# Second expert layer: the turns of the next rows and of the results moved between two passes through the width tree

### What does this kernel compute?

```python
def _L1_ffn_ref(x, Wg, W1, b1, W2, b2):
    B, S, D, F, E, K = (2, 1024, 512, 2048, 8, 2)
    ...                                   # xe: (8, 400, 512), the rows routed to each expert, padded with zeros
    h = jax.nn.gelu(jnp.einsum('ecd,edf->ecf', xe, W1) + b1[:, None, :], approximate=False)
    ye = jnp.einsum('ecf,efd->ecd', h, W2) + b2[:, None, :]
    out = ye[idx1, pos1] * (w1 * keep1)[:, None] + ye[idx2, pos2] * (w2 * keep2)[:, None]
    return out.reshape(b, s, d)
```

### What was edited?

On TensorE the turns of the next expert's rows and those of the results leave the leaves. They stand once, after the tree, so that they are reached when a leaf has been left, and before the next expert's tree. Since the width isn't known there, the results are turned for all 400 row places (128, 128, 128 and 16), not for the blocks that the width needs. VectorE's wait for these turns and its copies to `Y` leave its leaves in the same way, and cover all 400 places too. Order on TensorE before: first products, row turns, second products, result turns, branch out, branch in. After: first products, second products, branch out, row turns, result turns, branch in.

```diff
-    blocks = lambda w: [(n, min(128, w - 128 * n)) for n in range((w + 127) // 128)]
 ...
-                    dve.wait_ge(s_free, e + 1)
-                    dve.wait_ge(*P("z", e))
-                    for n, r in blocks(w):
-                        ins = dve.tensor_copy(Y[0:r, n, :], row_bank(n)[0:r, :])
-                    ins.then_inc(*V.done("z"))
 
                 by_level(dve, level_of(dve, e), 0, len(WIDTHS), [(V, V.next)], rows)
+                dve.wait_ge(s_free, e + 1)
+                dve.wait_ge(*P("z", e))
+                for n, r in enumerate(rows_of):
+                    ins = dve.tensor_copy(Y[0:r, n, :], row_bank(n)[0:r, :])
+                ins.then_inc(*V.done("z"))
 ...
+            def turn_results(e):
+                pe.wait_ge(*V(f"y{KD - 1}", e))
+                for n, r in enumerate(rows_of):
+                    for m in range(KD):
+                        ins = pe.transpose(row_bank(n)[0:r, m * 128:(m + 1) * 128], YT[:, m, n * 128:n * 128 + r], G.ident[:])
+                ins.then_inc(*P.done("z"))
 ...
-                    if not last:
-                        turn_rows(e + 1)
 ...
-                    pe.wait_ge(*V(f"y{KD - 2}", e))
-                    for n, r in blocks(w):
-                        for m in range(KD):
-                            if n == 0 and m == KD - 1:
-                                pe.wait_ge(*V(f"y{KD - 1}", e))
-                            ins = pe.transpose(row_bank(n)[0:r, m * 128:(m + 1) * 128], YT[:, m, n * 128:n * 128 + r], G.ident[:])
-                    ins.then_inc(*P.done("z"))
-
-                by_level(pe, level_of(pe, e), 0, len(WIDTHS), [(P, P.next), (PT, PT.next)], products)
+
+                by_level(pe, level_of(pe, e), 0, len(WIDTHS), [(P, P.next)], products)
+                if not last:
+                    turn_rows(e + 1)
+                turn_results(e)
```

### What did one profiled run look like?

How to read it: one execution, slowest core, us unless ns; L and a number is a source line. 1 busy time by engine, 2 the same in 40 slices (tenths; PEclk the granted TensorE clock), 3 DMA queues, 4 the chain that set the end, 5 groups by cost and what they waited for, 6 DMA issues and landing times. The chain is left out here.

```text
span 2135.7 us, 22374 instructions
## 1 busy us (share of the span) xinstructions
PE 1689.2 (79%) x7560; PEld 1178.2 (55%) x7561; DVE 725.3 (34%) x1568; ACT 490.7 (23%) x1077; POOL 242.6 (11%) x277
## 2 busy tenths in 40 slices
PE   0786778877959997599994999899629777878682
PEld 0684656653325443577671444455428676778682
DVE  7915999928560033100003544234320000000002
ACT  1323444310002101122221343345212211122110
POOL 0002444402020000100001000122030000000003
PEclk9756888768979999699996999689759888989896
DMA  6003132110040100699934000000434534345403
GB/s 212 3 13 115 61 103 93 41 48 0 0 177 0 79 0 7 215 353 311 310 129 154 15 15 8 28 0 0 161 113 156 191 118 149 132 176 190 176 17 108
DMA packets 87685, 223.14 MB, mean 104 GB/s; under 512 B 11267, under 2 KB 24979, under 8 KB 77812
## 3 DMA queue, kind: packets, MB, share of 16 engines
q1 hardware_dynamic: 80366, 202.69, 27.2%
q0 software_dynamic: 7168, 18.45, 2.8%
HBM read 197.35 MB, written 23.76 MB: 104 GB/s over the span
## 5 line engine op out<-in xcount | busy, mean ns | idle before, releaser
L1693 PE MATMUL pair_ph<-g_XT,slot_W 128*128 128x240 f32 (+6 forms) x1024 | 202.0, 364 | 97.9 <-issue 97.9
L1693 PEld LDWEIGHTS pair_ph<-g_XT,slot_W 128*128 128x128 f32 x1024 | 188.6, 208 | 110.7 <-issue 99.7
L1704 PE MATMUL pair_py<-g_NY,slot_W 128*128 128x240 f32 (+6 forms) x1024 | 182.2, 340 | 0.5 <-issue 0.5
L1619 DVE TENSOR_SCALAR g_NY<-pair_py,pair_b2e 128x240 f32<-128x240 f32 (+6 forms) x32 | 13.9, 434 | 485.9 <-PE pair_py L1704 485.9
L1704 PEld LDWEIGHTS pair_py<-g_NY,slot_W 128*128 128x128 f32 x1024 | 171.5, 190 | 9.0 <-issue 0.7
L1655 ACT ACTIVATE g_NY<-pair_ph,pair_b1e 128x240 f32<-128x240 f32 (+6 forms) x128 | 55.5, 434 | 357.7 <-PE pair_ph L1693 357.7
L1452 PEld LDWEIGHTS ffn_ph<-g_XT,slot_W 128*128 128x128 f32 x1024 | 117.5, 195 | 4.2 <-issue 4.2
L1452 PE MATMUL ffn_ph<-g_XT,slot_W 128*128 128x125 f32 x1024 | 117.7, 278 | 0.4 <-ACT g_XT L1406 0.4
L1471 PE MATMUL ffn_py<-slot_W,g_XT 128*125 128x512 f32 x256 | 111.8, 594 | 0.6 <-issue 0.5
L1075 PE MATMUL mlp_py<-slot_W,mlp_HT 128*100 128x512 f32 x256 | 111.1, 592 | 0.7 <-ACT mlp_HT L1039 0.7
L1383 DVE TENSOR_TENSOR ffn_Y<-ffn_py,ffn_b2r 125x512 f32<-125x512 f32 x8 | 5.5, 691 | 247.9 <-PE ffn_py L1471 190.7
(11 more groups left out here) (352 smaller groups left out, 2571.3 us busy)
## 6 DMA issues: line engine op xcount, KB each, us to landing
slot_W<-in_e_w_dram SPq DMA_DIRECT2D x32, 4096.0 KB, 23.5
topk_CT<-in_ctxT_dram SPq DMA_DIRECT2D x8, 1083.0 KB, 9.5
slot_W<-in_W_dram SPq DMA_DIRECT2D x2, 4096.0 KB, 21.5
topk_CR<-in_ctx_dram SPq DMA_DIRECT2D x8, 960.0 KB
rows<-kern_zeros SPq DMA_DIRECT2D x6, 1024.0 KB
pair_XE<-rows SPq DMA_DIRECT2D x8, 768.0 KB, 4.5
results<-pair_Y POOLq DMA_DIRECT2D x8, 768.0 KB, 4.0
topk_Wf<-in_Wf_dram SPq DMA_DIRECT2D x8, 512.0 KB, 3.2
```

The source lines that it names most:

```text
L1693: ins = pe.matmul(ph[:, f % 4, 0:w], W1[:, k, f * 128:(f + 1) * 128], XET[:, k, 0:w], start=k == 0, stop=k == KD - 1)
L1704: ins = pe.matmul(py[:, m % 2, 0:w], W2[:, f, m * 128:(m + 1) * 128], HT[:, f, 0:w], start=f == 0, stop=f == KF - 1)
```

### What were the times without the change?

| What | Value |
|---|---|
| time, median of 3 runs | 2142.98 us (2141.19 to 2144.82) |
| profiled execution: its own time | 2137.45 us |
| profiled execution: span of the trace | 2135.7 us |
| TensorE busy with matmuls in the span | 1689.2 us, 79% |
| VectorE, ScalarE busy | 725.3 us (34%), 490.7 us (23%) |
| instruction fetches, the two queues | 94 packets with 1.54 MB, 57 packets with 0.47 MB |

### What was expected?

TensorE's idle time between experts, leaving one leaf and entering another, was taken as the bound: 97.9 us over eight. Boundaries +8 us, early jump and queued turns -7 us, end +10 us: +11 us, 2153 us (2120 to 2174).

### Faster or slower?

Faster: a run takes 0.62% less time than it did.

The kernel after takes 2130.97 us (median of 5 runs, 2127.48 to 2135.29); the kernel before takes 2144.67 us beside it. The ratio is 0.9938, with a 95% interval of 0.9918 to 0.9958: faster by 0.6%, some 14 us. The profiled execution took 2127.48 us, with a span of 2125.7 us.

A forecast was written before the change was run, and what follows sets the result against it.

The forecast's parts named there:

- a jump begun before the last products end: At each boundary between experts, TensorE starts leaving early; with turns queued into the entry, guessed 1 us per boundary, -7 us.
- the turns queued into the entry: Turns queued while TensorE's sequencer already enters the next tree; with the early jump, guessed 1 us back per boundary, -7 us.
- the strongest way to the other side: Sequencer far ahead: leaving overlaps last products, turns fit into entry; 4 us less per boundary, tail +5 us, 2120 us.
- 7.7 us were added for the last expert's branch out: At the end, the last result turns wait until the leaf is left: +7.7 us of a tail of about +10 us.
- the idle time of 13.2 us: TensorE's wait at each of the other seven experts, estimated as 7.7 us for leaving a leaf and 5.5 us for entering.
- The 5.5 us: Estimate for entering a tree, from the first expert's wait, which has no leaf to leave.
- moving work that stays exposed saves nothing: Between two experts: putting 2.4 us of row turns and the result turns between leaving and entering saves nothing.
- the last Gelu is uncovered: In each leaf, the moved row turns no longer cover the last Gelu, 0.46 us.
- 1.2 - 0.5 us at seven boundaries: Per boundary: some 1.2 us for about eight added result turns, about 0.5 us back from the last bias addition's wait.

### Why was the prediction wrong?

The prediction said 2153 us, slower (its sum of +11 us on 2143 us makes 2154 us); the kernel became faster, 2131 us, inside the stated range but on the side that was held less likely. The main cause: the kernel before held TensorE's sequencer at the end of each leaf, in result turns that wait for VectorE's last bias addition, so that the branch out of the leaf could begin only when the last products and that addition were over. The change takes these turns out of the leaf, and the branch out now runs beneath the last products. Shown by one line: with a wait for that addition put back at the leaf's end, and everything else as in the changed kernel, the time goes from 2131.0 to 2167.6 us; with a wait for the addition before it, which is met early, it is 2133.0 us. Moving the result turns alone out of the leaf gives all of the gain (2127.4 us), moving the row turns alone gives none (2144.0 us against 2144.7 us).

Point by point:

- Right: what bounds the stage is the idle time between leaving one leaf and entering the next.
- Wrong, and decisive: "a jump begun before the last products end" was seen, but guessed at 1 us for each boundary together with the turns queued into the entry, 7 us in all. The idle time of the seven boundaries fell from 92.4 to 69.6 us (70.8 - 5.4 + 2.9 + 1.3), by 3.3 us each. An instruction packet now starts 1.6 to 3.3 us before the last products end, at each boundary; before, the first started 1.4 to 1.6 us behind them. This case stood in the prediction as the strongest way to the other side, with 2120 us.
- Wrong by the same step: at the end, 7.7 us were added for the last expert's branch out. It leaves 0.6 us of idle time, and the path behind the last products grew by 1.1 us, not 10 us.
- Mis-sized: the idle time of 13.2 us was split into 7.7 us for leaving and 5.5 us for entering. With the wait put back at the leaf's end, leaving shows as 3.7 us of idle time ahead of the turns. The 5.5 us came from the first expert's entry alone, and that entry took 5.4 to 10.4 us in the six kernels (before, after and four variants), one trace each.
- Half right: "moving work that stays exposed saves nothing". In the changed kernel the turns add their time. But with the row turns alone moved, the idle time fell from 92.4 to 76.6 us; it came to nothing because the turns, behind a pause of about 3 us, took 29.2 us instead of 16.9 us at the lower clock, and the Gelu was uncovered.
- Right: the last Gelu is uncovered, 3.2 us as summed. Turns and waits for the additions grew by 8.1 us (from 26.3 to 34.4 us over seven boundaries), where 1.2 - 0.5 us at seven boundaries, 4.9 us, was summed; at two boundaries the later turns ran behind a pause at a granted clock of 0.56 and 0.59, 1.90 us for eight instead of 1.02 us.
- Missing: TensorE's granted clock. The first products took 197.3 us instead of 202.0 us in all. At the seventh boundary, where the idle time ahead of them fell from 8.6 to 1.5 us, they began at a granted clock of 1.00 instead of 0.50 and took 15.9 us instead of 18.6 us.

The sum from the two traces: idle -22.8 us, first products -4.7 us, turns and additions +8.1 us, Gelu and a little idle time ahead of the second products +3.8 us, together -15.6 us; measured between first and last product, -15.1 us.

Not settled: why the idle time fell by 4.8 to 6.3 us at three boundaries and not at all at the first, although the branch out is hidden there too. With the result turns alone moved it did fall at the first, from 12.3 to 8.9 us. The sizes may depend on which leaf is left and which is entered, and on what else is loaded meanwhile; no run told those apart.

### What carries over to other kernels?

Look at what stands last in front of a branch to far code: a wait there can cost far more than its own half microsecond, here 36.6 us over eight experts, in part through the jump that is no longer hidden (13.8 us of idle time in the trace) and in part through the work behind it, which then ran at the lower clock (16.8 us). End such a block with work that is already queued and waits for nothing, and put what must wait behind the branch. And don't price a move by what is moved alone: here the place of one wait was worth more than the turns.

### What did the runs show of the hardware?

- TensorE's sequencer ran ahead of the matmuls: with nothing to wait for at the end of a leaf, an instruction packet started 1.6 to 3.3 us before the last products ended, at seven boundaries of seven. When it was held until the products were over, the packet started 1.4 to 1.5 us behind them, and the branch out left 3.4 to 3.9 us of idle time at each expert. The Trainium skill, "Runtime: NRT & Kernel Launch", section "Instruction fetch mechanics", says that a taken branch whose target isn't in the pages held forces a DMA fetch of the target page before execution can go on; the packets behind the held branch agree, and the page gives no time for it.
- A pause of 4.3 us was followed by turns at a granted clock of 0.54, where the same turns without a pause had 1.00: 7.3 us against 4.5 us. So the pause was followed by 2.8 us more, at work that was itself short.
